# Two input buffers, separate places for the first two batches, and five vector operations on other engines

### Which function is being tuned?

```python
xn = _layernorm(x)
s = attention(xn, Wq, Wk, Wv)               # one head of 128
g = _silu(top2_of_8_experts(xn))            # all 8 experts computed, H = 256
x = x + s * g
xn = _layernorm(x)
# Mamba: in_proj, causal conv of 4 taps, silu -> u (256 channels), then
delta = softplus(dt @ dt_proj_w.T + dt_proj_b)
def step(s, inp):                           # 512 tokens, 16 states per channel
    dA = exp(d_t[..., None] * A)
    dBu = d_t[..., None] * B_t[:, None, :] * u_t[..., None]
    s = s * dA + dBu
    return s, einsum('bds,bs->bd', s, C_t)
s = out_proj((y + u * D) * silu(z)) + xn
# routed sublayer: one of 8 experts per token, H = 512
g = _silu(alpha * y + (1 - alpha) * xn)
x = x + s * g
```

### Which lines change?

A second input buffer lets batch 1 be loaded at the start and each later batch one batch earlier. The bent lines are replaced by lists (OWN) that place each A and H step of the first batch, and each A step of the second, by itself; every other row has a new place, new lags and in part another PSUM bank. delta times u (du) and the addition of the tokens (ft) go from VectorE to GpSimd. Of the split of the B rows (the same matmul yields B and C), two of VectorE's four operations become copies on ScalarE, as a step of its own (bm), and VectorE's last subtraction becomes the step bl. gTf and the C rows share dt8 on other partitions.

```diff
+INDEX = {}
+for _r in ROWS:
+    INDEX[_r[:3]] = sum(1 for r in INDEX if r[0] == _r[0])
-def place(g, b, x):
...
+def place(r, b):
+    own = OWN.get((r[0], b))
+    return own[INDEX[r[:3]]] if own else r[3] + (b - AHEAD[r[0]])
...
-        late = place(r[0], b, (math.floor(r[3] * STEPS) + r[LAG[engine]]) / STEPS)
-        steps.append((round(late * STEPS, 3), t, k, (r[0], r[1:3], b)))
+        steps.append((math.floor(t * STEPS) + (0 if (r[0], b) in OWN else r[LAG[engine]]), t, k, (r[0], r[1:3], b)))
...
-        x_in = sb("x_in", [128, NT, D])
+        x_in = sb("x_in", [128, 2, NT, D])
...
-                elif g == "A" and name == "xin" and not b.is_(0):
-                    sp.wait_ge(sig["x1"], b.of(1))
+                elif g == "A" and name == "xin" and b.n > 1:
+                    sp.wait_ge(sig["x1"], b.of(1, -1))
                     load_x(b)
...
             load_x(Batch(0))
             for part, names in LOADS.items():
+                if part == "mamba":
+                    load_x(Batch(1))
...
+                elif name == "bm":                                     # ScalarE
+                    act.wait_ge(sig["bc_left"], b.of(1, 1))
+                    for k in (32, 64):
+                        last = go(bc3[k:k + 32, par], bank(g, ("bc", 0), b)[k:k + 32], ACT.Copy)
+                    last.then_inc(sig["bc_mid"], 1)
...
                 elif name == "bc":                                     # VectorE
-                    split_rest(g, step, b, bc3[:, par], "bc_hi", "bc3")
+                    dve.wait_ge(sig["bc_hi"], b.of(1, 1))
+                    V.tensor_tensor(w[0:96], w[0:96], bc3[:, par], ALU.subtract).then_inc(sig["bc_left"], 1)
+                elif name == "bl":
+                    low, w = bc3[64:96, par], bank(g, ("bc", 0), b)
+                    dve.wait_ge(sig["bc_mid"], b.of(1, 1))
+                    V.tensor_tensor(low, w[64:96], low, ALU.subtract).then_inc(sig["bc3"], 1)
...
-                    emptied(dve, g, ("dl", i), b)
-                    V.tensor_tensor(du[:, par, i], delta[:, par, i], u[:, par, i], ALU.mult).then_inc(sig["du%d" % i], 1)
...
-                if name == "ft":
-                    dve.wait_ge(sig["r0"], b.of(1, 1))
-                    V.tensor_tensor(fe[:], fe[:], xn1_tok[:, par], ALU.add).then_inc(sig["r1"], 1)
-                    dve.wait_ge(sig["r1"], b.of(1, 1))
...
+                elif name == "du":                                     # GpSimd
+                    emptied(pool, g, ("dl", i), b)
+                    G.tensor_tensor(du[:, par, i], delta[:, par, i], u[:, par, i], ALU.mult).then_inc(sig["du%d" % i], 1)
...
+                if name == "ft":
+                    pool.wait_ge(sig["r0"], b.of(1, 1))
+                    G.tensor_tensor(fe[:], fe[:], xn1_tok[:, par], ALU.add).then_inc(sig["r1"], 1)
```

More of the change, by code:

```diff
@@ L59 @@
 ROWS = [
[260 rows of a table removed]
-]
-WARP = {
[10 rows of a table removed]
[262 rows of a table added]
+]
+OWN = {
[5 rows of a table added]
+    ),
+    ("H", 0): (
+        -1.11900, -1.08467, -1.01476, -0.83547, -0.90068, -0.85797, -0.89443, -0.84069, -0.83471, -0.83140, -0.82978, -0.62226,
+        -0.81859, -0.79895, -0.81765, -0.90515, -0.81371, -0.74442, -0.61163, -0.90703, -0.69090, -0.71827, -0.58703, -0.54773,
+        -0.50916, -0.42023, -1.08490, -1.30874,
+    ),
[5 rows of a table added]
+    ),
 }
@@ L337 @@
 SPARE = 3
-def place(g, b, x):
-    points = WARP.get((g, b))
-    if points is None:
-        return x + (b - AHEAD[g])
-    k = 0
-    while k + 2 < len(points) and x > points[k + 1][0]:
-        k += 1
-    (x0, y0), (x1, y1) = points[k], points[k + 1]
-    return y0 + (x - x0) * (y1 - y0) / (x1 - x0)
-PLACES = sorted((place(r[0], b, r[3]), k, b) for k, r in enumerate(ROWS) for b in range(NB if r[0] != "P" else 1))
+INDEX = {}
[4 more added lines that the diff above has]
+    return own[INDEX[r[:3]]] if own else r[3] + (b - AHEAD[r[0]])
+PLACES = sorted((place(r, b), k, b) for k, r in enumerate(ROWS) for b in range(NB if r[0] != "P" else 1))
 ORDER = [(ROWS[k][0], ROWS[k][1:3], b) for _, k, b in PLACES]
@@ L481, in build @@
         gates = sb("gates", [128, NT, E])
-        gT_midp = sb("gT_midp", [128, T])
-        gTf = gT_midp[0:E]
-        midp = gT_midp.bitcast(BF16)[0:96, 0:T]
         hid = sb("hid", [128, 4, T])
@@ L498, in build @@
         dt8 = sb("dt8", [128, T])
-        bc_rows = dt8[0:2 * NS]
+        gTf, bc_rows = dt8[0:E], dt8[32:32 + 2 * NS]
         delta = sb("delta", [128, 2, NH, T])
@@ L541, in build @@
         sig = {n: sem(n) for n in (
-            "x_in", "mean0", "rstd0", "xn0", "smax", "g_in", "g_exp", "gates", "gT", "hot",
[1 row of a table removed]
[2 rows of a table added]
             "ab", "e_out", "e_one", "sp", "du0", "du1", "a_exp", "alpha", "r0", "r1", "siluF_e",
@@ L618, in load_x @@
             def load_x(b):
-                sp.dma_start(x_in[:], ins["x"][0][b.n].rearrange("(i p) d -> p i d", p=128)
-                             ).then_inc(sig["x_in"], 16)
+                sp.dma_start(x_in[:, b.n % 2], ins["x"][0][b.n].rearrange("(i p) d -> p i d", p=128)
+                             ).then_inc(sig["x_in%d" % (b.n % 2)], 16)
             def do(g, step, b):
@@ L1010, in a_step @@
                     since(act, sig["c_out"], b.of(16))
-                    go(bc_rows, w[0:2 * NS], ACT.Copy).then_inc(sig["c_rows"], 1)
+                    go(bc_rows, w[32:32 + 2 * NS], ACT.Copy).then_inc(sig["c_rows"], 1)
                     go(dt8[96:96 + RANK], w[96:96 + RANK], ACT.Copy)
                     go(bc3[:, par], w[0:96], ACT.Copy).then_inc(sig["bc_hi"], 1)
+                elif name == "bm":
[3 more added lines that the diff above has]
+                    last.then_inc(sig["bc_mid"], 1)
                 elif name == "sc":
@@ L1122, in tiles8 @@
                 return t[:].rearrange("p (i e) -> p i e", e=E)
-            def split_rest(g, step, b, dst, head, signal):
-                w = bank(g, step, b)
-                dve.wait_ge(sig[head], b.of(1, 1))
-                lk(g, V.tensor_tensor(w[0:96], w[0:96], dst, ALU.subtract))
-                V.tensor_copy(dst[32:64], w[32:64])
-                lk(g, V.tensor_copy(midp[64:96], w[64:96]))
-                V.tensor_tensor(dst[64:96], w[64:96], midp[64:96], ALU.subtract).then_inc(sig[signal], 1)
-                dve.wait_ge(sig[signal], b.of(1, 1))
-                dve.sem_inc(free_of(g, step, b), 1)
             def a_step(g, step, b):
@@ L1140, in a_step @@
                 if name == "ln0":
-                    dve.wait_ge(sig["x_in"], b.of(16, 16))
-                    moments(g, x_in, stats, mv, "mean0")
+                    dve.wait_ge(sig["x_in%d" % par], 16 * (b.n // 2 + 1))
+                    moments(g, x_in[:, par], stats, mv, "mean0")
                 elif name == "xn":
@@ L1145, in a_step @@
                     for t in range(NT):
-                        last = V.tensor_scalar(xn_tok[:, t], x_in[:, t], mv[:, t, 0:1], rstd[:, t:t + 1],
+                        last = V.tensor_scalar(xn_tok[:, t], x_in[:, par, t], mv[:, t, 0:1], rstd[:, t:t + 1],
                                                ALU.subtract, ALU.mult)
@@ L1204, in a_step @@
                     since(dve, sig["kept"], b.of(16))
-                    V.tensor_tensor(x_tok[:], x_in[:], r, ALU.add).then_inc(sig["x1"], 1)
+                    V.tensor_tensor(x_tok[:], x_in[:, par], r, ALU.add).then_inc(sig["x1"], 1)
                     dve.wait_ge(sig["x1"], b.of(1, 1))
@@ L1234, in a_step @@
                 elif name == "bc":
-                    split_rest(g, step, b, bc3[:, par], "bc_hi", "bc3")
+                    dve.wait_ge(sig["bc_hi"], b.of(1, 1))
[4 more added lines that the diff above has]
+                    V.tensor_tensor(low, w[64:96], low, ALU.subtract).then_inc(sig["bc3"], 1)
+                    dve.wait_ge(sig["bc3"], b.of(1, 1))
+                    dve.sem_inc(free_of(g, ("bc", 0), b), 1)
                 elif name == "sc":
@@ L1276, in f_step @@
                 par = b.n % 2
-                if name == "ft":
-                    dve.wait_ge(sig["r0"], b.of(1, 1))
-                    V.tensor_tensor(fe[:], fe[:], xn1_tok[:, par], ALU.add).then_inc(sig["r1"], 1)
-                    dve.wait_ge(sig["r1"], b.of(1, 1))
-                elif name == "silu":
+                if name == "silu":
                     dve.wait_ge(sig["siluF_e"], b.of(1, 1))
@@ L1353, in _, with split @@
             owned = [0]
-            def split(raw, parts, n):
+            def split(raw, parts):
                 own(V.tensor_copy(parts[:], raw))
@@ L1359, in split @@
                 V.tensor_copy(parts[32:64], raw[32:64])
-                own(V.tensor_copy(midp[64:96, 0:n], raw[64:96]))
-                own(V.tensor_tensor(parts[64:96], raw[64:96], midp[64:96, 0:n], ALU.subtract))
+                own(V.tensor_copy(parts[64:96], raw[64:96]))
+                own(V.tensor_tensor(parts[64:96], raw[64:96], parts[64:96], ALU.subtract))
```

(7 more changed lines are left out.)

### Where does the old version spend its time?

How to read it: one execution, slowest core, us unless ns; L and a number is a source line. 1 busy time by engine, 2 the same in 40 slices (tenths; PEclk the granted TensorE clock), 3 DMA queues, 4 the chain that set the end, 5 groups by cost and what they waited for, 6 DMA issues and landing times.

```text
span 1015.2 us, 15775 instructions
## 1 busy us (share of the span) xinstructions
PE 864.0 (85%) x4624; PEld 587.6 (58%) x4624; DVE 830.9 (82%) x1582; ACT 596.7 (59%) x1299; POOL 564.0 (56%) x500
## 2 busy tenths in 40 slices
PE   5995697999699978999699968999699967784995
PEld 3772375776467645776477645775377634451662
DVE  4235627889998998899988998899888999898795
ACT  3423544677566675767467665767477764564561
POOL 0010102655946595757765594748765597667574
PEclk9965698999799998999799989999799987886898
DMA  7200003223422323323332242332422333223442
GB/s 271 59 11 15 18 1 104 78 67 80 128 84 71 107 80 106 102 76 85 120 98 78 77 127 66 92 100 59 132 84 72 80 124 116 73 80 117 123 135 60
DMA packets 79428, 90.27 MB, mean 89 GB/s; under 512 B 8450, under 2 KB 49906, under 8 KB 78834
## 3 DMA queue, kind: packets, MB, share of 16 engines
q1 hardware_dynamic: 77298, 85.07, 27.9%
q0 software_dynamic: 2048, 4.20, 1.5%
HBM read 52.96 MB, written 13.04 MB: 65 GB/s over the span
## 4 chain that ended last, share of the span: by engine, by line
DVE 39%; PE 36%; issue 13%; POOL 6%; ACT 4%; SPq 1%; DVEq 0%; DMA 0%; POOLq 0%
DVE st L1302 14%; PE work L817 6%; PE work L823 5%; DVE acc L1188 4%; DVE b_row L1295 4%; PE work L746 3%; DVE dbu L1295 3%; PE work L858 2%; PE yacc L882 2%; POOL st L1463 2%; PE work L848 2%; PE work L719 2%; POOL y L1470 2%; ACT prob L938 2%; PE work L737 2%
## 5 line engine op out<-in xcount | busy, mean ns | idle before, releaser
L1463 POOL TENSOR_TENSOR st<-st,Cs 128x512 f32<-128x512 f32 x249 | 319.2, 1290 | 275.7 <-DVE st L1302 275.5
L882 PE MATMUL yacc<-st,w_ident 128*128 128x512 f32 x256 | 148.1, 665 | 55.7 <-POOL st L1463 55.7
L938 ACT ACTIVATE dA<-delta,Aneg 128x512 f32<-128x512 f32 x256 | 177.3, 721 | 13.6 <-DVE st L1302 13.4
L1302 DVE TENSOR_TENSOR_SCAN st<-dA,dbu 128x512 f32<-128x512 f32 x128 | 154.8, 1209 | 0.8 <-ACT dA L938 0.4
L1302 DVE TENSOR_TENSOR_SCAN st<-dA,b_row 128x512 f32<-128x512 f32 x123 | 148.7, 1209 | 1.6 <-POOL y L1470 1.3
L823 PEld LDWEIGHTS work<-w_w2a,hid 128*128 128x128 f32 x1024 | 121.7, 192 | 34.1 <-issue 14.4
L938 ACT ACTIVATE hsT<-work,hs 128x128 f32<-128x128 f32 x352 | 100.0, 367 | 63.9 <-PE work L848 63.7
L1470 POOL TENSOR_TENSOR y<-y,st 128x512 f32<-128x512 f32 x105 | 133.8, 1275 | 4.2
L938 ACT ACTIVATE hid<-work,w_b1a 128x512 f32<-128x512 f32 x128 | 88.0, 687 | 80.9 <-PE work L817 80.4
L823 PE MATMUL work<-w_w2a,hid 128*128 128x128 f32 x1024 | 126.2, 277 | 4.2 <-DVE delta L1270 4.2
L817 PE MATMUL work<-xnT,w_w1a 128*128 128x512 f32 x256 | 128.1, 596 | 1.1 <-ACT ys L938 1.1
(11 more groups left out here) (190 smaller groups left out, 1270.8 us busy)
## 6 DMA issues: line engine op xcount, KB each, us to landing
Cs<-c_dram SPq DMA_DIRECT2D x128, 256.0 KB, 3.6
hs<-w_w1f SPq DMA_DIRECT2D x88, 258.0 KB, 2.4
xs_in<-xs_dram SPq DMA_DIRECT2D x16, 256.0 KB, 2.9
ys_dram<-ys SPq DMA_DIRECT2D x16, 256.0 KB, 2.8
w_w1f<-in_w1f_dram SPq DMA_DIRECT2D x1, 2064.0 KB, 7.9
x_in<-in_x_dram SPq DMA_DIRECT2D x8, 256.0 KB, 4.1
w_w2f<-in_w2f_dram SPq DMA_DIRECT2D x1, 2048.0 KB, 13.0
kept_dram<-x_tok SPq DMA_DIRECT2D x8, 256.0 KB, 2.6
```

The lines of the kernel that those rows point to most:

```text
L882: mm(yacc[:], ident[:], state(s), start=False, stop=(n == NS - 1)).then_inc(sig["y_sum0"], 1)
L938: return nc.scalar.activation(out, in_, func, **k)
L1302: V.tensor_tensor_scan(state(s), dA[:, s % DECAYS], (dbu0, rows_bank(n, b))[h][:], 0.0, ALU.mult, ALU.add).then_inc(sig["scan"], 1)
L1463: G.tensor_tensor(state(s), state(s), Cs[:, b.of(NS, n) % C_BUFS], ALU.mult).then_inc(sig["P"], 1)
```

### How long did it take before?

| | before |
|---|---|
| median of 3 runs | 1019.86 us (1012.12 to 1021.39) |
| profiled execution | 1017.02 us, span 1015.2 us |
| PE busy | 864.0 us (85%) |
| VectorE (DVE) busy | 830.9 us (82%) |
| ScalarE (ACT) busy | 596.7 us (59%) |
| GpSimd (POOL) busy | 564.0 us (56%) |
| the chain that ended last | DVE 39%, PE 36%, issue 13%, POOL 6%, ACT 4% |

### Faster or slower?

New time over old: 0.9633, so faster.

The changed kernel takes 982.14 us (median; 980.66 to 983.75) against 1016.91 us for the kernel before in the same comparison: ratio 0.9633, 95% interval 0.9581 to 0.9685 (the quotient of the two medians is 0.9658). The profiled execution's span is 981.9 us, 33.3 us shorter than the 1015.2 us of before.

What follows compares the result with a forecast made beforehand. It took VectorE as the bound from the first scan on, after a serial start; 1020 - 20 (start) - 22 (batches) + 2 (GpSimd's queue) = 980 us, predicted as 979 us, between 955 and 1003 us.

Steps and rivals of the forecast that it cites:

- the start: Before the first scan: second batch's experts begin near 102 instead of 124.5 us; first scan starts some 20 us earlier.
- the second buffer: At the start: with separate places, lets the second batch's front (97.7 to 124 us) run inside the first batch's Mamba input.
- the batches: Each batch: VectorE loses 3.7 us of work, about 3.5 us gained in each of the first seven; 22 us in all.
- The strongest way to the other side: Each batch: VectorE waits 6 us for du or ScalarE's split, front gains nothing; about 1042 us (slower by over 1%: 0.04).
- TensorE nearly level: In a batch: TensorE, at 94 of 105 us, is then nearly level with VectorE and may keep a few us.
- Products behind GpSimd's queue: In the batches: products now waiting behind GpSimd's queue take 2 us off the gain.

### Why was the prediction right, and where its steps were not?

The time was predicted as 979 us and is 982.14, but the start, the second buffer and the batches each came out by another way than forecast, and that the sum fits is in part luck. It promised 40 us off a base of 1020 us; the measured gain is 34.8 us from 1016.91. Two of its own figures do not add up, with little effect: 3.5 us in seven batches are 24.5 us, not 22, and the sum is 980 us, not 979.

**Main cause.** Measured against the kernel before, a third of the gain is the start, and two thirds come in the batches. Of the 33.3 us by which the profiled execution is shorter, 10.3 are there at the second scan and 23.0 come later. Putting the first two batches back in their serial order, with the preparation of the weights, gave 999.08 us: interleaving the second batch's first layer with the first batch's Mamba input is worth 16.9 us in the changed kernel, where the serial start is slower than it was before. The batches' share needs three parts of the change together. With du, the token addition and the split back on VectorE the kernel took 1027.78 us; with one input buffer 1004.19 us; with the moved operations alone in the old kernel 1054.08 us, slower than that kernel's 1015.00 us. In none of these were the other steps placed anew for what was taken out, so they show that the parts need each other, not what each is worth alone. The five middle batches, in us:

| kernel | mean period | VectorE busy | VectorE not busy |
|---|---|---|---|
| before | 111.59 | 101.72 | 9.87 |
| changed | 109.34 | 99.92 | 9.42 |
| changed, first two batches serial | 109.22 | 99.93 | 9.29 |
| changed, operations back on VectorE | 116.02 | 105.95 | 10.07 |
| before, operations moved | 116.64 | 98.36 | 18.28 |
| changed, one input buffer | 112.44 | 99.61 | 12.83 |

Of the 2.25 us that a middle batch gained, 1.80 are work that VectorE no longer does. With the operations back the batch grows by VectorE's work; with the moves alone, or one buffer, it grows by VectorE's waits.

**The start: 20 us predicted; 17.5 measured at the first scan, 10.3 at the second.** The prediction let the second batch's experts begin near 102 us, when the last delta matmul of the first batch is done. That matmul ended at 102.0 us, but the rest of the scores, the softmax and the gates came behind it. ScalarE worked on the first batch's delta from 102.08 us and began the second batch's softmax at 108.34, and the first expert matmul was at 113.60 us instead of 124.52: 10.9 us earlier, not 22. The first scan still came 17.5 us earlier, since it no longer waits for the last two experts; their accumulations and the residual addition follow it, and the second scan gained only 10.3 us.

**The second buffer: wrong place.** It was given as what lets the second batch's front start early. With one buffer the first scan was at 145.7 us, against 147.03 with two. The buffer pays in the batches: without it VectorE waits 2.9 us a batch for its input, and TensorE up to 6.5 us for the routed tokens.

**The batches: 22 us predicted, 23.0 us measured from the second scan on, by another sum.** VectorE was said to lose 3.7 us a batch, nearly all of it gain. The operations did leave (692 ns twice, 910, 683 and 689), but its work in a full batch fell by 1.7 us only, from 101.83 to 100.14: the normalisation of the second layer rose from 728 to 1091 ns for each of its four instructions, that of the first from 340 to 414. The five middle batches gained 2.25 us each, 11.2 in all. Another 5.8 us came in the first scan batch behind its second scan, 1.2 in the seventh and 4.9 in the last, which has no du and no split. At the new places the last batch took 66.54 us with the operations moved and with them back on VectorE; the prediction had given the new places no price there.

**TensorE nearly level: held.** In the changed kernel TensorE has 100.01 us of work in a batch of 108.72, VectorE 100.14, and of the chain of work that ended last 55% of the span lies on TensorE and 21% on VectorE, against 36% and 39% before. The middle batches take 107.35 to 111.58 us, with TensorE's busy time between 96.0 and 103.6 us.

**Products behind GpSimd's queue: small, as forecast, but only at the new places.** Between 290 and 820 us no wait of VectorE for GpSimd is listed in the changed kernel, and ScalarE's tanh waits 3.8 us in all for the token addition there. At the old places the tanh waited up to 5.6 us for it and VectorE 4.7 us for the tanh, and a batch grew by 5.0 us. The strongest way to the other side had the size, 6 us a batch, but saw it in waits for du or the split, and at the new places.

### What carries over to other kernels?

When work moves between in-order engines, the steps that wait for it must move too: the same moved operations cost 39 us at the old places (1054.08 against 1015.0) and saved 46 us at the new ones (982.14 against 1027.78), with no other step placed anew in either pair. Price a vector operation by what it costs beside its neighbour's work, not by its idle-time duration (the token addition took 0.66 to 1.66 us by its place), and look at untouched operations of the engine that was relieved. A second buffer is worth what it lets the next step do early: here not at the start, where it seemed to belong, but in every batch, where a load that had to wait held up VectorE and the loads behind it.

### What did the runs show of the hardware?

Some VectorE operations stretch when GpSimd is busy. The 128x128 normalisation took 320 to 332 ns at its shortest and 1429 at its longest; beside back-to-back GpSimd operations four took 4.12 us, with GpSimd idle 1.11. The 128x512 product du and the token addition, each with two inputs in SBUF, took 692 and 910 ns in a batch of the kernel before. With the new places and the operations back on VectorE one du took 691 ns and the next 1392, the token addition 1660; two scans later the token addition took 660. The longer du stood beside two GpSimd products and ended 0.56 us after them:

```profile
487.20 2.49 POOL L1469 TENSOR_TENSOR st<-st,Cs 128x512 f32<-128x512 f32 x2
488.86 1.39 DVE L1278 TENSOR_TENSOR du<-delta,u 128x512 f32<-128x512 f32 x1
```

Others did not stretch. The products for the scans, whose first input lies in PSUM, stayed at means of 683 to 696 ns in both of these kernels, and the moments' BATCH_NORM_STATS2, with a single input, took 266 to 296 ns in the kernel before and the changed one. The Trainium skill, in "SBUF — State Buffer", section "Who interferes with whom", states that VectorE and GpSimd share one pair of SBUF ports as an exclusive lock, taken for a whole instruction, so that the one that issues second waits for the first. It states that a VectorE instruction with two SBUF inputs contends with a GpSimd instruction that reads SBUF, and that one in a two-port mode, which tensor_scalar can enter, contends with GpSimd. The trace agrees: the longest of the four normalisations in the batch shown took 1427 ns, about one GpSimd operation of 1.27 us, and the longer du ended only behind GpSimd's products.

Sixty-four matmuls with a single column each took 10.76 us in the changed kernel, at 57.08 us, where TensorE would have waited for the layer norm anyway, at a mean granted clock of 0.65. They took 13.81 us between the two delta matmuls of the serial start, at a granted clock of 0.50, the lower of its two levels (1.2 GHz). There they delayed the first scan: with them back at their old place it came at 168.9 us instead of 182.1.
